# Half of the state-space products with C moved to TensorE, with the decays held in SBUF

**Trace summary.** One profiled execution on the slowest core, in us unless ns is written; L12 is line 12 of the kernel. 1 busy time (PEld: TensorE's weight loads), 2 busy tenths in 40 slices (PEclk: granted clock), 3 DMA queues, 4 the chain that ended last, 5 costly groups with the idle time before them and its releaser, 6 DMA issues.

```text
span 1493.5 us, 17939 instructions
## 1 busy us (share of the span) xinstructions
PE 1278.2 (86%) x6708; PEld 605.1 (41%) x6708; DVE 1016.5 (68%) x1297; ACT 524.7 (35%) x926; POOL 771.7 (52%) x834
## 2 busy tenths in 40 slices
PE   7899999987487877996477788979899999899978
PEld 3444543542133323442133233534545543444564
DVE  3467762556999999657999999363467762532992
ACT  2046554212654444105444443102046544122321
POOL 5344433410799999302999999123234433511333
PEclk9899999998598998995799889989899999999979
DMA  6670000301500000005000000301650000234401
GB/s 186 167 171 3 3 2 2 92 22 38 224 14 8 7 14 7 22 28 214 34 7 15 7 1 5 84 2 39 142 114 3 3 2 2 85 92 135 114 3 57
DMA packets 90902, 80.91 MB, mean 54 GB/s; under 512 B 29921, under 2 KB 78433, under 8 KB 88641
## 3 DMA queue, kind: packets, MB, share of 16 engines
q1 hardware_dynamic: 85824, 73.09, 17.6%
q10 hardware_dynamic: 3456, 6.29, 1.2%
q0 software_dynamic: 1536, 0.40, 0.1%
HBM read 62.79 MB, written 16.58 MB: 53 GB/s over the span
## 4 chain that ended last, share of the span: by engine, by line
PE 53%; POOL 27%; DVE 12%; issue 4%; ACT 2%; DMA 1%; SPq 0%; DVEq 0%; POOLq 0%; ACTq 0%
POOL arena L1070 12%; PE PS L1310 6%; POOL Wg L1070 5%; PE PS L323 5%; PE PS L399 5%; PE PS L355 4%; POOL arena L1042 4%; PE PS L386 4%; PE PS L923 4%; PE PS L902 3%; PE PS L755 3%; PE PS L633 3%; POOL Wg L1042 3%; PE PS L427 2%; DVE nmf L501 2%
## 5 line engine op out<-in xcount | busy, mean ns | idle before, releaser
L501 DVE TENSOR_REDUCE nmf<-PS 128x1 f32<-128x384 f32 (+3 forms) x352 | 203.6, 635 | 44.7 <-PE PS L357 44.6
L473 ACT ACTIVATE arena<-PS 128x1024 f32<-128x1024 f32 (+3 forms) x256 | 172.3, 707 | 146.3 <-PE PS L386 145.9
L953 PE MATMUL PS<-arena,ident 128*128 128x512 f32 x336 | 175.1, 658 | 49.8 <-POOL arena L1042 49.8
L1070 POOL TENSOR_TENSOR arena<-arena 128x1024 f32<-128x1024 f32 x84 | 195.6, 2349 | 2.2 <-DVE arena L1145 1.4
L591 POOL TENSOR_SCALAR_AFFINE_SELECT arena<-arena 128x256 f32<-128x256 f32 x256 | 103.0, 408 | 174.4 <-ACT arena L473 155.7
L1023 ACT ACTIVATE PS<-arena 128x511 f32<-128x511 f32 x256 | 165.7, 679 | 50.0 <-DVE arena L1156 29.9
L953 PE MATMUL PS<-Wg,ident 128*128 128x512 f32 x176 | 98.5, 701 | 76.1 <-DVE Wg L1160 39.9
L355 PE MATMUL PS<-arena 96*128 96x384 bf16 (+3 forms) x512 | 130.9, 306 | 10.7 <-DVE arena L492 4.8
L1156 DVE TENSOR_TENSOR_SCAN PS<-PS,arena 128x1024 f32<-128x1024 f32 x54 | 123.3, 2284 | 10.1 <-POOL arena L1070 9.3
L953 PEld LDWEIGHTS PS<-arena,ident 128*128 128x128 f32 x336 | 68.5, 210 | 149.2 <-issue 78.6
L902 PE MATMUL PS<-XT,arena 128*128 128x512 f32 x256 | 124.3, 601 | 0.0
(11 more groups left out here) (179 smaller groups left out, 2183.0 us busy)
## 6 DMA issues: line engine op xcount, KB each, us to landing
arena<-bc_dram SPq DMA_DIRECT2D x16, 1024.0 KB, 12.3
arena<-in_m_win SPq DMA_DIRECT2D x32, 256.0 KB, 2.6
split_q<-arena SPq DMA_DIRECT2D x48, 128.0 KB
arena<-split_q SPq DMA_DIRECT2D x16, 384.0 KB, 5.1
heads_qkv<-arena ACTq DMA_DIRECT2D x24, 256.0 KB, 2.6
arena<-heads_qkv SPq DMA_DIRECT2D x80, 64.0 KB, 2.7
arena<-split_q SPq DMA_DIRECT2D x16, 256.0 KB, 5.9
X<-in_x SPq DMA_DIRECT2D x4, 512.0 KB, 5.8
```

The source lines that it names most:

```text
L473: nc.scalar.activation(PT[:, v % 2, 2 * pair:2 * pair + 2, 0:w], PS[:, 2 + u % 2 * 2:4 + u % 2 * 2, 0:w], ACT.Exp, scale=SCALE).then_inc(m ...
L501: nc.vector.tensor_reduce(nmf[:, g % 2, qt, h:h + n], PS[:, ABANKS[a % NA], 0:n * (qt + 1) * P].rearrange("p (h n) -> p h n", h=n), AX.X, ...
L953: last = nc.tensor.matmul(PS[:, 4 + k % 2, :], ident[:, :], chunk_buffer(q)[:, e, :], start=False, stop=c == NCH - 1 and e == 1)
L1070: nc.gpsimd.tensor_tensor(chunk_buffer(q), dtu[:, k % 2, :].unsqueeze(1).broadcast_to([P, 2, SEQ]), Bbc[:, 2 * c:2 * c + 2, :], ALU.mult). ...
```

**Timings so far.**

| what | value |
|---|---|
| median of 3 runs | 1494.07 us |
| the profiled execution's own time | 1495.26 us |
| its span in the trace | 1493.5 us |
| TensorE matmul busy | 1278.2 us (86%) |
| VectorE busy | 1016.5 us (68%) |
| GpSimd busy | 771.7 us (52%) |
| ScalarE busy | 524.7 us (35%) |
| mean granted clock of TensorE | 0.922 |
| scans of the first batch | 401.2 to about 612 us |
| scans of the second batch | about 720 to 929.5 us |

**Reference program.**

```python
dt = softplus(ts @ W_dt.T + b_dt)
A = -exp(A_log)
def step(state, inp):
    dt_t, B_t, C_t, u_t = inp
    dA = exp(dt_t[..., None] * A)
    state = state * dA + (dt_t * u_t)[..., None] * B_t[:, None, :]
    y = einsum('bdn,bn->bd', state, C_t)
    return (state, y)
_, ys = lax.scan(step, init, xs)
y = ys.transpose(1, 0, 2) + x * D
y = y * silu(gate)
return y @ W_out.T
```

**Modification.** Of the eight chunks of a tile four (0, 2, 4, 6) are now handled on TensorE: the states are scanned into SBUF, TensorE transposes each 128 x 128 block into PSUM, ScalarE copies it back to SBUF, and TensorE multiplies it by a diagonal block of C, which accumulates in the tile's PSUM bank. For this GpSimd clears all but the diagonals of the C blocks of these four chunks with an affine_select of 128 x 1024 each, once a batch. One chunk (5) stays on GpSimd, three (1, 3, 7) on VectorE. The decays are written to two SBUF buffers in place of PSUM, and the turned states to two more; these take the room of the feed-forward weights Wf, Wbt and bias_f, which are loaded again behind the scans.

```diff
-        POOL_C = (1, 4, 6)
+        PE_C, POOL_C, DVE_C = (0, 2, 4, 6), (5,), (1, 3, 7)
+        C_BEHIND, T_BEHIND = 3, 2
+        dA_ring = [Wf[:, 2 * r:2 * r + 2, :] for r in range(2)]
+        hT = [Wbt[:, :], bias_f[:, :]]
...
+        def scan_steps(b):
+            steps = []
+            for q in range(SCANS * b, SCANS * (b + 1) + 2):
+                if q < SCANS * (b + 1):
+                    if q % NCH == 0:
+                        steps.append(("skip", q // NCH))
+                    if on_pe(q):
+                        steps.append(("turn", q))
+                if SCANS * b <= q - 2 < SCANS * (b + 1) and not on_pe(q - 2):
+                    steps.append(("sum", q - 2))
+                if q < SCANS * (b + 1) and q % NCH < KC:
+                    steps.append(("gate", q))
+                if SCANS * b <= q - 1 < SCANS * (b + 1) and on_pe(q - 1):
+                    steps.append(("back", q - 1))
+            return steps
...
# TensorE
+                    elif kind == "turn":
+                        pe.wait_ge(m["scn"], q + 1)
+                        pe.wait_ge(m["hct"], 2 * among(PE_C, q))
+                        for e in range(2):
+                            for tt in range(NTB):
+                                last = nc.tensor.transpose(PS[:, 2 + e, tt * P:tt * P + P],
+                                                           chunk_buffer(q)[:, e, tt * P:tt * P + P], ident[:, :])
+                        last.then_inc(m["rel"], 1)
+                    elif kind == "back":
+                        pe.wait_ge(m["cdiag"], (b * len(PE_C) + PE_C.index(c)) + 1)
+                        for e in range(2):
+                            pe.wait_ge(m["hct"], 2 * among(PE_C, q) + e + 1)
+                            for tt in range(NTB):
+                                last = nc.tensor.matmul(PS[:, 4 + k % 2, tt * P:tt * P + P], hT[e][:, tt * P:tt * P + P],
+                                                        Cbc[:, 2 * c + e, tt * P:tt * P + P], start=False, stop=False)
+                        last.then_inc(m["back"], 1)
...
# ScalarE
+            def turned(q):
+                if on_pe(q):
+                    act.wait_ge(m["rel"], RELEASED.index(q) + 1)
+                    act.wait_ge(m["back"], among(PE_C, q))
+                    for e in range(2):
+                        nc.scalar.copy(hT[e], PS[:, 2 + e, :]).then_inc(m["hct"], 1)
...
-                            last = nc.scalar.activation(PS[:, q % 2 * 2 + e, 1:SEQ], dt_[:, i, 1:SEQ], ACT.Exp,
+                            last = nc.scalar.activation(dA_ring[q % 2][:, e, 1:SEQ], dt_[:, i, 1:SEQ], ACT.Exp,
                                                         scale=Aneg[:, i, 2 * c + e:2 * c + e + 1])
...
# GpSimd
                         if i == 0 and c % 2 == 0:
                             pool.wait_ge(bc_in[c // 2], 2 * DMA * (b + 1))
+                            nc.gpsimd.affine_select(out=Cbc[:, 2 * c:2 * c + 2, :], in_=Cbc[:, 2 * c:2 * c + 2, :],
+                                                    compare_op=ALU.is_equal, fill=0.0, base=0,
+                                                    pattern=[[0, 2 * NTB], [1, P]], channel_multiplier=-1).then_inc(m["cdiag"], 1)
...
# VectorE
-                        h = PS[:, q % 2 * 2:q % 2 * 2 + 2, :]
-                        dA = h.rearrange("p n t -> p (n t)")
+                        h = PS[:, 0:2, :]
...
-                        nc.vector.tensor_tensor_scan(v if on_pool(q) else dA, dA, v,
+                        nc.vector.tensor_tensor_scan(h.rearrange("p n t -> p (n t)") if c in DVE_C else v,
+                                                     dA_ring[q % 2].rearrange("p n t -> p (n t)"), v,
                                                      0.0, ALU.mult, ALU.add).then_inc(m["scn"], 1)
...
# SyncE
+            sp.dma_start(Wf[:, :, :], f_wbase.rearrange("(k p) n -> p k n", p=P)).then_inc(w_ffn, DMA)
+            sp.dma_start(Wbt[:, :], f_bt).then_inc(w_ffn, DMA)
+            sp.dma_start(bias_f[:, :], f_bias.partition_broadcast(P)).then_inc(w_ffn, DMA)
```

More of the change, by code:

```diff
@@ L617, in ffn_pe @@
             m = fm[s]
-            pe.wait_ge(w_ffn, 4 * DMA)
+            pe.wait_ge(w_ffn, (4 if s == FFN_0 else 7) * DMA)
             for t in range(NT):
@@ L772, in hybrid_kernel @@
                     "z_ps", "z_free", "ex", "w1", "r", "dtr", "ln", "dt",
-                    "zero", "dA", "u", "scn", "hc_d", "hc_p", "diag", "y",
+                    "zero", "dA", "u", "scn", "hc_d", "hc_p", "diag",
+                    "cdiag", "rel", "hct", "back",
                     "tz", "yg"]
@@ L785, in hybrid_kernel @@
         Wdt = at(6656, 1024)
-        h_zero = at(5116, 2)
         dtu = at(7680, 1024).rearrange("p (r n) -> p r n", r=2)
@@ L811, in hybrid_kernel, with among, on_pe @@
         NCH = NSTATE // 2
-        POOL_C = (1, 4, 6)
-        C_BEHIND = 3
+        PE_C, POOL_C, DVE_C = (0, 2, 4, 6), (5,), (1, 3, 7)
+        C_BEHIND, T_BEHIND = 3, 2
+        SCANS = NCH * DTILES
+        dA_ring = [Wf[:, 2 * r:2 * r + 2, :] for r in range(2)]
+        hT = [Wbt[:, :], bias_f[:, :]]
+        def among(chunks, q):
+            return q // NCH * len(chunks) + sum(c in chunks for c in range(q % NCH))
+        def on_pe(q):
+            return q % NCH in PE_C
         def on_pool(q):
             return q % NCH in POOL_C
-        def products_on_pool(q):
-            return q // NCH * len(POOL_C) + sum(c in POOL_C for c in range(q % NCH))
         def wait_product(eng, q):
             if on_pool(q):
-                eng.wait_ge(mm_["hc_p"], products_on_pool(q + 1))
+                eng.wait_ge(mm_["hc_p"], among(POOL_C, q + 1))
             else:
[L827 to L832, removed]
+                eng.wait_ge(mm_["hc_d"], among(DVE_C, q + 1))
+        def scan_steps(b):
[13 more added lines that the diff above has]
+            return steps
+        RELEASED = [q for b in range(BATCH) for kind, q in scan_steps(b) if kind in ("turn", "sum")]
         MRING = [("in", 0, i) for i in range(DTILES)]
@@ L845, in hybrid_kernel, with states_done @@
         WIN = [x for x in MRING if x[0] in ("in", "gate")]
+        def states_done(eng, b):
+            eng.wait_ge(mm_["rel"], SCANS * b)
+            eng.wait_ge(mm_["back"], among(PE_C, SCANS * b))
         def mamba_sp(sp):
@@ L875, in mamba_sp @@
                 if b >= 1:
-                    wait_products(sp, NCH * DTILES * b)
+                    states_done(sp, b)
                 for q in range(4):
@@ L942, in mamba_pe @@
                                      start=True, stop=True).then_inc(m["z_ps"], 1)
[L943 to L950, removed]
+                for kind, q in scan_steps(b):
+                    if kind == "skip":
+                        k = q
+                        if k >= 2:
+                            pe.wait_ge(m["yg"], k - 1)
+                        pe.wait_ge(m["diag"], k + 1)
+                        nc.tensor.matmul(PS[:, 4 + k % 2, :], diag[:, k % 2, :], xs_[b][:, k % DTILES, :], start=True, stop=False)
+                        continue
+                    k, c = q // NCH, q % NCH
+                    if kind == "gate":
+                        project_step("gate", b, k % DTILES, c)
+                    elif kind == "turn":
[14 more added lines that the diff above has]
+                        last.then_inc(m["back"], 1)
+                    elif kind == "sum":
                         wait_product(pe, q)
@@ L954, in mamba_pe @@
                                                     start=False, stop=c == NCH - 1 and e == 1)
-                        last.then_inc(m["y"], 1)
-                        if c < KC:
-                            project_step("gate", b, i, c)
+                        last.then_inc(m["rel"], 1)
                 pe.wait_ge(m["yg"], DTILES * (b + 1))
@@ L976, in skip_term @@
                 if k >= 2:
-                    act.wait_ge(m["y"], NCH * (k - 1))
+                    act.wait_ge(m["rel"], RELEASED.index(NCH * (k - 1) - 1) + 1)
                 i = k % DTILES
                 nc.scalar.activation(diag[:, k % 2, :], ident[:, :], ACT.Identity, scale=Dp[:, i:i + 1]).then_inc(m["diag"], 1)
+            def turned(q):
[4 more added lines that the diff above has]
+                        nc.scalar.copy(hT[e], PS[:, 2 + e, :]).then_inc(m["hct"], 1)
             act.wait_ge(m["par"], 8 * DMA)
@@ L1008, in mamba_act @@
                 act.wait_ge(m["dt"], b * DTILES + 1)
-                act.wait_ge(m["zero"], b + 1)
+                act.wait_ge(m["zero"], 1)
                 act.wait_ge(m["bc_out"], DMA * (b + 1))
@@ L1015, in mamba_act @@
                         q = k * NCH + c
-                        if q >= 2 and on_pool(q - 2):
+                        if q >= 2:
                             act.wait_ge(m["scn"], q - 1)
[L1018 to L1021, removed]
                         for e in range(2):
```

(41 more changed lines are left out.)

**Estimate beforehand.** Scans and GpSimd's work, excluding each other, were taken to bound the stage: 38.5 to 40.7 us a tile against 27, 185 to 220 us over 16 tiles, plus some 12 us of selections and the reload; 1705 us predicted, 1630 to 1755.

**After the run.** Slower: a run takes 12.4% more time than it did.

The changed kernel takes 1679.38 us, the median of four runs (1677.56 to 1682.14), against 1493.9 us before on the same chips: the ratio is 1.1239, with a 95% interval of 1.1218 to 1.126. It is 185 us slower. The profiled execution took 1678.66 us with a span of 1676.9 us.

The account below looks back on a forecast made before the run.

Parts of the forecast that it names:

- the scans and GpSimd's reads of SBUF exclude each other: State-space stage: scans reading both operands from SBUF would alternate with GpSimd's work, adding 185 to 220 us over 16 tiles.
- The sum: One channel tile: 18.2 + 21.2 + 1.3 = 40.7 us, less handover gains, giving 38.5 to 40.7 us against 27.
- the gain of each handover: Overlap where scan and GpSimd product swap turns: up to 0.27 us off for each of eight handovers a tile.
- The selections of the diagonals: Eight diagonal selections of 128x1024 on GpSimd, claimed to add some 12 us more.
- The reload of 1.5 MB of weights: Loading the feed-forward weights again behind the scans, claimed to cost a few microseconds at most.
- TensorE at 24 to 28 us a tile: TensorE's time for a tile with four turned chunks, their transposes, matmuls and weight loads: about 24 to 28 us.
- The strongest way to the other side: Scan does not exclude GpSimd; VectorE or TensorE sets 24 us a tile, 1455 us in total; faster given 0.09.

**Why the prediction was right.**

The measured 1679.38 us lies in the range of 1630 to 1755 us, 26 us under the predicted 1705 us. The steps one by one:

**Main cause: the scans and GpSimd's reads of SBUF exclude each other.** The change moved the decays from PSUM to SBUF, so that the scan on VectorE reads two SBUF operands. The prediction took from one other operation of the trace before, an addition of two SBUF tensors beside a GpSimd product, that the two would then alternate. (It wasn't the only one there: a scalar_tensor_tensor of 128x512 on VectorE with both inputs in SBUF took 0.68 us at its fastest and 1.09 us where it began inside a GpSimd product.) They do: a scan and a product take 4.30 us as a pair, each ending some 2.15 us behind the other's end, where both together took 2.35 us side by side before. With the decays moved alone, and no turned chunk, the kernel took 1745.91 us; with the turned chunks alone and the decays in PSUM, 1482.96 us against 1495.06 before. And with the decays in SBUF, but GpSimd filling the input buffers by a memset, which reads nothing, in place of its products, a scan beside a memset took 2.28 us. The loss of 185 us is therefore the decays' place, and the other half of the change makes it smaller, since it takes two products a tile off GpSimd.

**The sum.** Predicted: 8 scans, 9 GpSimd products and one small one, 38.5 to 40.7 us a tile. Measured: 37.95 us, from 8 x 4.30 + 2.3 + 1.3 = 38.0. The term that was mis-sized is the gain of each handover: at most 0.27 us was taken, and 4.30 us a pair is 0.33 us less than 2.28 + 2.35. Over 128 pairs those 0.06 us are 8 us, by which already the lower end was too high. The forecast of 1705 us stood between the two ends: less 1494 us and 12 us for the selections, below, it leaves 39.2 us a tile, and over sixteen tiles that is 20 of the 26 us. The other 6 us lie outside the tiles: selections, reload and all else together added 185.5 - 179.4 = 6.1 us.

**The selections of the diagonals** were sized at some 12 us for eight. In the changed kernel the median of them takes 3.08 us, a scan's turn included; with the decays in PSUM the median takes 1.10 us. The stage ended 180.8 us later, about what the sixteen tiles alone give (16 x 11.21 = 179.4 us). Part of their cost is made up elsewhere: the first scan of the changed kernel starts 5 us earlier, at 396.1 against 401.2 us. From the first scan of a batch to its last it takes 93.0 us more than before, where 63 chunks at the steady rate give 88.3; some 4.7 us a batch are left for four selections and whatever else differs at its start. No run has the selections alone, so their cost is not shown closer than that.

**The reload of 1.5 MB of weights** was called a few microseconds at most. VectorE's work is 180.8 us later at the end of the stage and 180.9 us later some 295 us behind it, past the layer that uses these weights, so the reload is off the path. The spans differ by 183.4 us; the cause of the last 2.5 us, which come in the last layers, is open.

**TensorE at 24 to 28 us a tile** fits the changed kernel: it was busy there for 105.56 us of 150, that is 26.7 us a tile of 37.95 at a granted clock of 0.83, and is on no step of the chain of waits. With the decays in PSUM it was busy for 134.2 us of 150, 22.4 us a tile of 25.09 at a granted clock of 1.00, which is below the forecast; there its transposes are on the chain of waits, with 10% of it.

**The strongest way to the other side**, 1455 us without exclusion, named the right hinge and too large a gain. With the exclusion avoided, by the decays back in PSUM, the kernel took 1482.96 us: the tile fell only to 25.09 us and not to 24, and the scans waited for decays that ScalarE wrote behind the copies of the turned blocks (2.1 us of idle time a tile). That layout isn't the changed kernel's own, so the two can't be compared to the microsecond.

The Trainium skill's page "SBUF — State Buffer", section "Who interferes with whom", says that a VectorE instruction with two SBUF inputs contends with a GpSimd instruction that reads SBUF and not with one that only writes it. Both halves are borne out here: 4.38 us for a scan beside a product, 2.28 us beside a memset. The same section calls the contention an exclusive lock. The trace agrees, but for the 0.33 us a pair that do overlap: a scan, which takes 2.28 us where nothing holds it, ended 2.16 us behind the product that it had waited for.

**What to carry to other kernels.**

Where VectorE and GpSimd run side by side, count the SBUF inputs of each VectorE instruction. Moving one operand of a VectorE instruction from PSUM to SBUF can cost the whole overlap with GpSimd: here 2.35 us for a pair became 4.30 us, and that outweighed taking two C products a tile off each of the two engines. If PSUM banks are wanted for something else, look first for a slot that is free at that moment: with the transposed blocks in the PSUM slot of the decays that their own scan had just used up, the turned chunks made the kernel 0.8% faster than before (1482.96 us against 1495.06), where with the decays in SBUF it was 12% slower. And look at the duration of an instruction as well as at its idle time: a blocked engine shows as busy.

**What the runs showed of the hardware.**

The exclusion is strict in its turns: where GpSimd reads SBUF and a scan has both inputs there, VectorE and GpSimd take turns one by one, and the share that overlaps is about 0.33 us a pair. A short GpSimd instruction waits as a long one does; what counts is when it comes. In the changed kernel's timeline a GpSimd operation on a single column, which takes 0.22 us elsewhere, stood behind a scan for its whole turn:

```profile
1107.35 4.38 DVE L1208 TENSOR_TENSOR_SCAN PS<-Wf,arena 128x1024 f32<-128x1024 f32 x1
1109.55 2.19 POOL L114 TENSOR_SCALAR rstd<-mv 128x1 f32<-128x1 f32 x1
```

The scans of the changed kernel that write PSUM are the longer ones on average, 4306 against 3589 ns, which looks like a cost of the output. The timeline speaks against that: a scan of 3.12 us at 512.02 us, which writes SBUF, begins behind a product of VectorE's own, when 1.2 us of GpSimd's turn of 2.1 us are over, while a scan of 4.38 us, which writes PSUM, began at the start of such a turn; both end 2.16 us after GpSimd does. Beside memsets the shortest scans of the two kinds take 2.27 and 2.26 us.
